# Tail of an attention walk: row sums of the last chunks as ones strips on TensorE, weight splits moved to GpSimd, six output banks

### What does this kernel compute?

```python
x = x + xattn(layernorm(x), ctx)      # 16 heads of 32, relative bias, 2048 keys per batch
x = x + retnet_and_glu(layernorm(x))  # below
x = x + moe_top1(layernorm(x))        # 8 experts, 512 -> 2048 -> 512

# xattn
q, k, v = x @ wq, ctx @ wk, ctx @ wv
weights = softmax(q @ k.T + bias)     # exp(s - max) / row sum
return (weights @ v) @ wo

# retnet_and_glu
h = rmsnorm(x) * ln1_w
q, k, v, g = h @ Wq.T, h @ Wk.T, h @ Wv.T, sigmoid(h @ Wg.T)
y = retention(q, k, v, gamma)         # here as (decay * (k q)) v on 128 x 128 blocks
y = g * group_norm(y)
x = x + y @ Wo.T
x + (silu(h2 @ gate_w.T) * (h2 @ up_w.T)) @ down_w.T   # h2 = rmsnorm(x) * ln2_w
```

### What does the change do?

From unit SUM_FROM (116: the last three chunks of the last batch) on, GpSimd adds nothing up. TensorE makes the row sums there: `sum_strips` takes sixteen products with ones straight from each unit's weights, collecting in one bank, and for the first group of units also one product with the total that GpSimd had so far. The row sums are then inverted in one instruction instead of four. GpSimd takes low parts of weights and a product with the causal mask over from VectorE; the weights' first item is loaded in four parts and split before the first job, which itself moves behind the value product; the high and the low part of the second item stand in separate steps. Behind the walk, jobs, retention steps and evictions change places, and the products with Wo go to six banks (4, 6, 0, 1, 2, 3) instead of two.

```diff
 TAIL_JOBS = 4 * G
-SPLIT_AT = {LAST_T - 1: [(0, c) for c in range(DC)]}
-SPLIT_AT |= {LAST_T + t0 + c // 2: [(i, c), (i, c + 1)] for i, t0 in ((1, 2), (2, 6), (3, 8)) for c in (0, 2)}
+SPLIT_AT = {LAST_T + t0 + c // 2: [(i, c), (i, c + 1)] for i, t0 in ((1, 1), (2, 5), (3, 8)) for c in (0, 2)}
+SUM_FROM = LAST * C * G + G
+OUT_BANKS = (4, 6, 0, 1, 2, 3, 4, 6)
...
+    u = min(u, SUM_FROM - 1)
     return ST * (u + 1) - sum(1 for w in range(u + 1) if w // G % C == 0)
...
-        item_raw = [x_res[:, 0:4], x_res[:, 0:4], x_res[:, 0:4], late, z[:, 0:4], z[:, 4:8], z[:, 4:8]]
+        item_raw = [None, x_res[:, 0:4], x_res[:, 0:4], late, z[:, 0:4], z[:, 4:8], z[:, 4:8]]
+        first_raw = [x_res[:, 0], x_res[:, 1], x_res[:, 2], q[:, 2].rearrange("p g t -> p (g t)")]
         item_w = [(w_hi[:, s], w_lo[:, s]) if s < 2 else (ctx_hi[:, 0], ctx_lo[:, 0]) for _, s in ITEMS]
...
                         sp.dma_start(rate_tmp[:, 0:H], env["gamma"].unsqueeze(0).broadcast_to([P, H])).then_inc(const_in, 16)
+                    if t == LAST_T:
+                        sp.wait_ge(item_lo, DC)
+                        load_item(1)
                     if a in ((5, 6) if b == 0 else (2, 3)) and b < B:
...
                         load_x(0, PARTS[0])
-                    if t in (TURN_STEP + 1, TURN_STEP + 3):
+                    if t == TURN_STEP:
+                        sp.wait_ge(st_mm, (LAST - 1) * C * H)
+                        sp.dma_start(first_raw[HALF - 1], env["Wk"].rearrange("(c p) n -> p c n", p=P)[:, HALF - 1]
+                                     ).then_inc(rk_in[1], 16)
+                    if TURN_STEP < t < TURN_STEP + HALF:
                         c = t - TURN_STEP - 1
-                        sp.wait_ge(turned, B + c + 2)
-                        sp.dma_start(x_res[:, c:c + 2], env["Wk"].rearrange("(c p) n -> p c n", p=P)[:, c:c + 2]
-                                     ).then_inc(rk_in[c // 2], 16)
+                        sp.wait_ge(turned, B + c + 1)
+                        sp.dma_start(first_raw[c], env["Wk"].rearrange("(c p) n -> p c n", p=P)[:, c]
+                                     ).then_inc(rk_in[c % 2], 16)
                     if t == LAST_T + 1:
-                        sp.wait_ge(item_lo, DC)
-                        load_item(1)
                         sp.wait_ge(ctx_lo_done, B * C * DC)
...
                         first_shift(i // (C * G) * G + i % (C * G))
-                    if 0 <= t - LAG < LAST_T:
+                    if 0 <= t - LAG < SUM_FROM:
                         add_up(t - LAG)
+                    if t == LAST_T - 1:
+                        pool.wait_ge(item_lo, 2)
+                        item_low(0, 2)
+                pool.wait_ge(item_lo, 2 * DC)
+                item_low(2)
+                item_low(3)
+                pool.wait_ge(decay_exp, 3)
+                pool.tensor_tensor(decay[:], decay[:], causal.unsqueeze(1).broadcast_to([P, H, T]), ALU.mult
+                                   ).then_inc(decay_step, 1)
                 item_low(4)
...
                         high_part(n + 1, g)
+                    if t == LAST_T:
+                        keep_shift((B - 1) * G + G - 2)
                     if 0 <= t - LAG < LAST_T:
                         exponent(t - LAG)
                     if t < LAST_T:
                         keep_k(t)
                     elif t - LAST_T < TAIL_JOBS:
                         keep_job(t - LAST_T)
+                    if t == LAST_T - 1:
+                        item_high(0, 0)
+                        item_high(0, 1)
                     if t in TURN_AT:
                         high_h(TURN_AT[t])
                     i = t - SHIFT_STEP
-                    if i >= 0 and i % (C * G) < G and i // (C * G) < B:
+                    if i >= 0 and i % (C * G) < G and i // (C * G) < B and t != LAST_T:
                         keep_shift(i // (C * G) * G + i % (C * G))
+                    if t == LAST_T - 1:
+                        item_high(0, 2)
+                        item_high(0, 3)
                     if 0 <= t - Q_STEP < B:
...
                 keep_job(16)
+                for c in range(DC):
+                    item_high(4, c)
                 keep_job(17)
                 keep_y(0)
                 roots(2)
-                for c in range(DC):
-                    item_high(4, c)
                 keep_job(18)
                 keep_y(1)
                 high_h(LAST)
+                keep_job(19)
                 keep_y(2)
-                keep_job(19)
+                keep_job(20)
                 keep_y(3)
                 for c in range(DC):
                     item_high(5, c)
+                keep_job(21)
+                keep_job(22)
                 act.activation(gT[0], gT[0], ACT.Sigmoid).then_inc(gate_done, 1)
-                for n in range(20, 24):
-                    keep_job(n)
+                keep_job(23)
+                keep_job(24)
                 norm_roots(0)
-                for n in range(24, 28):
+                for n in range(25, 28):
                     keep_job(n)
...
                         dve.wait_ge(wo_mm, b)
-                    src = misc[:, g * T:(g + 1) * T] if b < LAST else bank[g][:, 0:T]
-                    dve.reciprocal(aT[:, g, :], src).then_inc(rinv_done, 1)
+                    dve.reciprocal(aT[:, g, :], misc[:, g * T:(g + 1) * T]).then_inc(rinv_done, 1)
...
                             normal(b)
-                    for i, c in SPLIT_AT.get(t, ()):
-                        item_low(i, c)
+                    for i, c in SPLIT_AT.get(t - 1, ()):
+                        if i == 1:
+                            dve.wait_ge(item_lo, DC)
+                            item_low(i, c)
                     if 0 <= t - MOMENT_STEP2 < HALF - 1:
                         moment(HALF + t - MOMENT_STEP2)
                     if t == ROOT_STEP2 + 1:
                         scales(1)
+                    if t == ROOT_STEP2 + 2:
                         dve.wait_ge(front, FRONT_SCALES[1])
-                    if 0 <= t - ROOT_STEP2 - 1 < HALF - 1:
-                        normal(HALF + t - ROOT_STEP2 - 1)
+                        dve.wait_ge(item_lo, 4 * DC)
+                    if 0 <= t - ROOT_STEP2 - 2 < HALF - 1:
+                        normal(HALF + t - ROOT_STEP2 - 2)
                     if t in (DECAY_STEP, DECAY_STEP + 1):
...
                             dc.then_inc(decay_step, 1)
-                    if t == DECAY_STEP + 3:
-                        dve.wait_ge(decay_exp, 3)
-                        dve.tensor_tensor(decay[:], decay[:], causal.unsqueeze(1).broadcast_to([P, H, T]), ALU.mult
-                                          ).then_inc(decay_step, 1)
-                for g in range(G):
-                    invert(LAST * G + g)
+                dve.wait_ge(total_mm, G * B)
+                dve.wait_ge(wo_mm, LAST)
+                dve.reciprocal(aT[:], misc[:].rearrange("p (g t) -> p g t", g=G)).then_inc(rinv_done, G)
                 divide(LAST)
...
                 normal(LAST)
+                low_h(LAST)
+                weigh(2)
                 pair_stats(0)
-                weigh(2)
-                low_h(LAST)
                 pair_stats(1)
...
                 gate(4)
+                keep(1)
+                gate_lo(4)
                 gate(5)
-                gate_lo(4)
-                keep(1)
+                keep(2)
+                gate_lo(5)
                 gate(6)
-                gate_lo(5)
-                keep(2)
+                keep(3)
+                gate_lo(6)
                 gate(7)
-                gate_lo(6)
-                keep(3)
                 gate_lo(7)
...
                     pe.wait_ge(add_step, adds_done(C * G * (b + 1) - G + g))
-                    if b == LAST:
-                        if g == 0:
-                            pe.wait_ge(shifted, HG * LAST_T)
-                            pe.wait_ge(h_lo_done, LAST)
-                    elif g:
+                    if g:
                         pe.wait_ge(shift_out, (b + 1) * G + g)
                     elif b:
                         pe.wait_ge(x_done, b)
                     else:
                         pe.wait_ge(shift_out, G)
-                    dst = misc[:, g * T:(g + 1) * T] if b < LAST else bank[g][:, 0:T]
                     for j in range(HG):
-                        mm = pe.matmul(dst[j * DH:(j + 1) * DH, :], ones[:], total[:, g, j, :], start=True, stop=True)
+                        mm = pe.matmul(misc[j * DH:(j + 1) * DH, g * T:(g + 1) * T], ones[:], total[:, g, j, :],
+                                       start=True, stop=True)
                     mm.then_inc(total_mm, 1)
+
+                def sum_strips(u):
+
+                    m, g = divmod(u, G)
+                    pe.wait_ge(exp_done, 2 * (u + 1))
+                    if u == SUM_FROM:
+                        pe.wait_ge(x_done, LAST)
+                    if u < SUM_FROM + G:
```

(64 more changed lines are left out.)

### What does the profiler show before the change?

One profiled execution on the slowest core, in us unless ns is written; L12 is line 12 of the kernel. 1 busy time (PEld: TensorE's weight loads), 2 busy tenths in 40 slices (PEclk: granted clock), 3 DMA queues, 4 the chain that ended last, 5 costly groups with the idle time before them and its releaser, 6 DMA issues. The chain is left out here.

```text
span 1946.7 us, 40378 instructions
## 1 busy us (share of the span) xinstructions
PE 1872.8 (96%) x16872; PEld 1430.1 (73%) x16872; DVE 1129.4 (58%) x2135; ACT 812.7 (42%) x1350; POOL 941.9 (48%) x735
## 2 busy tenths in 40 slices
PE   7999999999999999999999999878979999899998
PEld 6777777677677677677677676656757788799997
DVE  4436557556556656656656667576564353555555
ACT  3234434344344344344334344344434241366654
POOL 2116677677678677668677666566620000100003
PEclk9999999999999999999999999889989999899999
DMA  6122122121121121112212220311022202799994
GB/s 213 55 89 75 34 77 72 39 77 62 49 82 61 50 77 51 60 56 72 65 50 66 66 72 23 107 35 45 23 85 89 97 1 91 272 409 369 364 364 150
DMA packets 110230, 204.12 MB, mean 105 GB/s; under 512 B 9792, under 2 KB 47472, under 8 KB 104944
## 3 DMA queue, kind: packets, MB, share of 16 engines
q1 hardware_dynamic: 108784, 197.53, 29.3%
q0 software_dynamic: 1280, 4.20, 0.6%
HBM read 187.52 MB, written 14.18 MB: 104 GB/s over the span
## 5 line engine op out<-in xcount | busy, mean ns | idle before, releaser
L419 POOL TENSOR_TENSOR arena<-arena,probT 128x512 f32<-128x512 f32 x448 | 579.8, 1294 | 258.3 <-ACT probT L498 230.0
L710 DVE TENSOR_REDUCE negm<-bank 128x1 f32<-128x512 f32 x512 | 327.0, 686 | 179.6 <-PE bank L1037 175.2
L691 DVE TENSOR_TENSOR probT<-bank,arena 128x512 f32<-128x512 f32 (+1 forms) x512 | 291.5, 616 | 201.7 <-PE bank L1049 200.4
L498 ACT ACTIVATE probT<-probT 128x1024 f32<-128x1024 f32 x256 | 271.0, 1059 | 257.5 <-DVE probT L691 244.7
L492 ACT ACTIVATE arena<-bank 128x512 f32<-128x512 f32 x128 | 76.4, 597 | 464.0 <-PE bank L1010 464.0
L395 POOL TENSOR_TENSOR h_lo<-ctx_raw,h_hi 128x512 fp32r<-128x512 f32 x124 | 160.6, 1295 | 172.7 <-ACT h_hi L475 168.2
L1067 PEld LDWEIGHTS bank<-probT,arena 128*32 128x32 f32 x4096 | 104.1, 109 | 91.3 <-ACT probT L498 85.7
L1049 PEld LDWEIGHTS bank<-q,k 32*128 32x128 f32 x4096 | 126.8, 187 | 54.7 <-issue 44.1
L1010 PE MATMUL bank<-h_hi,w_hi 128*128 128x512 f32 x512 | 152.7, 420 | 11.4 <-ACT h_hi L475 11.4
L1049 PE MATMUL bank<-q,k 32*128 32x128 f32 x4096 | 151.1, 284 | 8.7 <-DVE probT L691 8.0
L1010 PE MATMUL bank<-w_hi,h_hi 128*128 128x512 f32 x512 | 152.3, 419 | 0.0
(11 more groups left out here) (269 smaller groups left out, 2870.6 us busy)
## 6 DMA issues: line engine op xcount, KB each, us to landing
arena<-w SPq DMA_DIRECT2D x10, 4096.0 KB, 14.7
w_sb<-w SPq DMA_DIRECT2D x40, 1024.0 KB, 7.7
x_res<-bias_table SPq DMA_DIRECT2D x64, 512.0 KB, 4.9
ctx_raw<-ctxT SPq DMA_DIRECT2D x124, 256.0 KB, 3.1
slots<-arena SPq DMA_DIRECT2D x17, 256.0 KB, 3.0
arena<-down SPq DMA_DIRECT2D x11, 256.0 KB, 2.6
b_sb<-b SPq DMA_DIRECT2D x10, 256.0 KB, 6.7
arena<-slots SPq DMA_DIRECT2D x10, 256.0 KB, 5.9
```

The lines of the kernel that those rows point to most:

```text
L419: pool.tensor_tensor(total[:, g], total[:, g], part, ALU.add).then_inc(add_step, 1)
L498: act.activation(pT[:, u % 2, j:j + 2], pT[:, u % 2, j:j + 2], ACT.Exp).then_inc(exp_done, 1)
L691: dve.tensor_tensor(pT[:, u % 2, j, i0:], sc[:, i0:], shift[:, g, j].unsqueeze(1).broadcast_to([P, ST - i0, T]), ALU.add).then_inc(shifted, 1)
L710: dve.tensor_reduce(negm[:, c, h:h + 1], sc[:], AX.X, ALU.max, negate=True).then_inc(max_done, 1)
```

### How long did it take before?

| what | value |
|---|---|
| time, median of 3 runs | 1944.57 us (1943.42 to 1947.36) |
| profiled execution, its own time | 1948.82 us |
| its span | 1946.7 us |
| TensorE busy | 1872.8 us (96%) |
| weight load busy | 1430.1 us (73%) |
| VectorE busy | 1129.4 us (58%) |
| GpSimd busy | 941.9 us (48%) |
| ScalarE busy | 812.7 us (42%) |
| granted TensorE clock, whole span | 0.984 |
| TensorE busy, 1180 to 1210 us | 29.42 of 30 us |
| TensorE busy, 1270 to 1300 us | 22.25 of 30 us, granted clock 0.89 |
| TensorE busy, 1300 to 1330 us | 23.67 of 30 us, granted clock 0.89 |

### Did it help?

New time over old: 0.9878, so faster.

The changed kernel takes 1922.36 us (median of 4 runs, 1921.44 to 1922.52) where the kernel before, run beside it, takes 1945.96 us (1943.42 to 1948.65). The ratio is 0.9878, 95% interval 0.986 to 0.9895: 23.6 us less. 1929 us was predicted, with a range of 1920 to 1940.

The account below looks back on a forecast made before the run. TensorE, held up by waits and slow clock in the walk's tail, could regain 35 us; three quarters, 26, less 12 for strips gives 14, plus one or two from the mixer's end: 1929 us, range 1920 to 1940.

Parts of the forecast that it names:

- What bounds the tail: Last sixteen walk steps: TensorE busiest but held up, waiting 11.4 us for low parts, 8.0 for shifted scores, 3.9 for a bank.
- The shifted scores' 8.0 us: Walk's tail: TensorE waits 8.0 us because VectorE may not overwrite weight buffers before GpSimd's adds, 11.54 us per two units.
- The low parts' 11.4 us: Walk's tail: three TensorE waits for new weights' low parts, 11.4 us, recoverable by an early first split and GpSimd taking most others.
- The clock's 12 us: After long TensorE waits: lower clock, first product group 2.07 us instead of 1.20, about 2.5 us lost at each of five places.
- The strips' cost, 12 us: Added on TensorE: twelve units of sixteen strip matmuls, each unit costing 1.0 us like a value product's, 12 us in all.
- Three quarters of 35 us: Share expected back of 11.4 + 8.0 + 3.9 + 12 us of waits and slow clock: 26 us, before the added matmuls' cost.
- The smoother end of the mixer, one or two microseconds beside the bank wait: Mixer's end: running more smoothly gains one or two us on top of the 14 us net.
- The strongest way to be slower: Waits merely move to late scores, exponentials or gated operands: under 10 us back against 12 us added, about 1948 us; chance 0.05.

### Why was the prediction right, and what it had wrong?

The kernel gained 23.6 us (1945.96 to 1922.36 us, ratio 0.9878, 0.986 to 0.9895), where 1929 us, some 16 us less than before, was forecast. The main cause: TensorE, which bounds the tail of the walk, did not work less but stopped waiting and stopped running at the slow clock, a granted 0.50. In the last sixteen steps it had been idle 24.6 of 124.8 us at a granted clock of 0.89; after the change it is idle 2.9 of 103.8 us at 1.00. The gain has four parts, found by taking the change back in steps and reading, in each trace, when the next phase starts:

| step back | next phase starts | part |
|---|---|---|
| changed kernel | 1419.10 us | |
| splits of the third and fourth weight back on VectorE, a step behind the high parts | 1418.94 us | 0 |
| low parts of three weights again in the same step as their high parts | 1424.94 us | 6.0 us |
| first weight again loaded late and split just ahead of its job | 1431.42 us | 6.5 us |
| old order behind the walk, two output banks | 1437.92 us | 6.5 us |
| row sums back on GpSimd (the kernel before) | 1447.14 us | 9.2 us |

The medians of the runs go the same way: 1922.36, 1921.82, 1928.28, 1934.07, 1940.12 us, and 1945.96 to 1951.22 us for the kernel before. By them the middle three parts are 6.5, 5.8 and 6.1 us. The last is the least certain: 5.8 to 11.1 us, by which median of the kernel before is taken. For the same reason the traces add up to 28.0 us where the medians beside each other give 23.6: the traced execution of the kernel before took 1948.82 us. The parts are known to some two microseconds; the waits in the traces show where they lie.

**What bounds the tail.** The prediction said that TensorE is held up there by three kinds of waits: 11.4 us for low parts of weights, 8.0 us for shifted scores and, at the output, 3.9 us for a bank. Right: all three are gone after the change.

**The shifted scores' 8.0 us.** The prediction laid them to GpSimd: VectorE may not overwrite a buffer of weights before GpSimd's adds have read it. GpSimd has a part in them: with the adds of the last three chunks left out and no strips in their place they fell to 3.0 us, with strips to 1.5 us. But the path that was named is not the one that the trace shows, and this step of the prediction fails. In the tail of the kernel before VectorE waited for an add once, 1.2 us, and TensorE waited at most 0.3 us behind it; until 1314 us GpSimd itself stood waiting for exponentials ahead of most units, 1.9 to 5.7 us at a time. Ahead of TensorE's longest wait for the scores, VectorE was waiting for ScalarE and then working slowly. A row of TensorE and three of VectorE:

```profile
1304.67 2.09 PE L1049 MATMUL bank<-q,k 32*128 32x128 f32 x32 [5.23 <-DVE probT L691]
```

```profile
1297.70 3.46 DVE L772 TENSOR_TENSOR w_lo<-arena,w_hi 128x512 fp32r<-128x512 f32 x2 [3.93 <-ACT w_hi L554]
1301.09 1.65 DVE L929 TENSOR_SCALAR arena<-ctx_raw,r_small 128x128 f32<-128x128 f32 x8
1302.65 2.47 DVE L691 TENSOR_TENSOR probT<-bank,arena 128x512 f32<-128x512 f32 x4
```

The two low parts were held up 3.93 us by a high part that came late, then took 3.46 us beside GpSimd's adds; with the strips alone the same two take 1.29 us and TensorE's wait there is 1.51 us. So the adds cost time by slowing VectorE, which the prediction did not tell. Two low parts on VectorE take 2.85 us and eight decay products 5.75 us while GpSimd adds; beside an idle GpSimd they take 1.28 and 1.65 us. Not every instruction is stretched: the scores' shift takes 2.48 us for four at 1265.72 us, beside the adds, and 2.47 us at 1302.65 us, where GpSimd is idle. Why the adds slow the one and not the other, no run here shows. That the forecast counted these 8.0 us as won is thus in part luck: the change takes the adds away, by whichever path they cost time.

**The low parts' 11.4 us.** The prediction took the early split and the move of splits to GpSimd together as the cure, without a mechanism. That moving splits to GpSimd matters is its other reading that failed: with those of the third and fourth weight back on VectorE the time is 1921.82 us, the same. What matters is how long ahead of a low part, in steps, ScalarE is given its high part. In the kernel before, both stood in the same step; in ScalarE's program the high part comes only behind this step's exponentials and the eviction of this step's job. Ahead of the first of these low parts the exponentials ended at 1239.1 us and the eviction at 1239.6 us, then ScalarE waited 2.02 us for the weight's load and began the high part at 1241.62 us. VectorE waited for high parts 17.7 us in six places, with the shifted scores of the next unit behind in its program. In the kernel before, a row of TensorE's timeline (the turned scores of a unit) and two of VectorE's:

```profile
1239.06 1.17 PE L1049 MATMUL bank<-q,k 32*128 32x128 f32 x32
```

```profile
1242.28 3.24 DVE L772 TENSOR_TENSOR w_lo<-x_res,w_hi 128x512 fp32r<-128x512 f32 x2 [4.26 <-ACT w_hi L554]
1245.44 0.41 DVE L690 TENSOR_TENSOR probT<-bank,x_res 128x256 f32<-128x256 f32 x1
```

The scores were ready at 1240.2 us and were shifted from 1245.44 us on, 5.2 us late. With a step between high and low part, the waits of VectorE for high parts are gone and 6.0 us with them. That VectorE did not take the scores first shows in the 4.26 us of idle time above: for the last two of them, from 1240.2 to 1242.28 us, it ran nothing while scores that were ready stood behind the split in its program.

**The clock's 12 us.** The prediction added 12 us for products at the slow clock behind five long waits. The trace of the kernel before shows it at all five, and the size is near. The extra time is against the same products at a granted clock of 1.00 (a job's first group 1.20 us, its three groups 2.9 us; a scores group 1.17 us):

| wait of TensorE | products behind it from | granted clock 0.50 | first group | extra |
|---|---|---|---|---|
| low part, 3.52 us | 1218.54 us | 1218 to 1224 us | 2.08 us | 2.7 us |
| low part, 3.91 us | 1252.88 us | 1252 to 1258 us | 2.07 us | 2.5 us |
| low part, 3.98 us | 1281.30 us | 1279 to 1285.5 us | 2.08 us | 2.1 us |
| shifted scores, 5.23 us | 1304.67 us | 1303 to 1309.5 us | 2.09 us | 2.3 us |
| bank, 3.38 us | 1427.65 us | 1429.5 to 1432.5 us | 1.16 us, the third 1.91 us | 1.7 us |

That is 11.3 us together. Behind the bank wait the clock fell only when products had run for over a microsecond. A sixth place the prediction did not count: behind 1.69 us of waiting for low parts of the layer's input (and 1.21 us for exponentials shortly before), at 1340.27 us, the first group took 1.92 us, at a granted clock of 0.50 from 1340.5 to 1343.5 us. In the kernel after, the clock is granted at 1.00 throughout the tail, behind its longest wait (2.05 us, to 1224.75 us) too; so no length of wait at which the clock falls can be read from these traces. A wait of 3.9 us costs about 6.5 us here, and the slow clock had to be counted with the waits.

**The strips' cost, 12 us.** Too high: a unit of strips takes 0.87 us, not the 1.0 us of a value product, 10.4 us in all. With the strips' products left out of the kernel that has only the strips, it was 7.0 us faster by its median (1933.1 against 1940.12 us), 7.7 us by the traces, since part of them had filled waits.

**Three quarters of 35 us.** The prediction took waits and slow clock together as 35 us and let three quarters of it come back, 26 us. This was the term that was mis-sized. The gain of 23.6 us and the strips' 10.4 us make 34.0 us given back, nearly all of it; the tail of the walk alone gave back 21.0 us net, so over 31 us.

**The smoother end of the mixer, one or two microseconds beside the bank wait.** Low. The order behind the walk and the six banks together are worth 6.5 us. Of this, the longer wait for a bank was 3.4 us with slow clock behind it (one group of products there took 1.91 us instead of 1.07, at a granted clock of 0.50), and 2.4 us came back as waits for low parts of gated values; a wait of 2.0 us for decayed scores fell to 0.6, and one of 1.4 us ahead of a job came. Banks and order were not tried apart.

**The strongest way to be slower** was that the waits merely move. Some did: 2.6 us for maxima (0.6 us before) and 2.4 us for gated values. None is over 2.1 us, and the granted clock is 1.00 around them (1214.80 to 1318.60 and 1400 to 1418 us).

### What carries over to other kernels?

When an engine is given an instruction whose input another engine makes late in the same step, put a step between the two, by giving the input earlier or the instruction later, here worth 6.0 us: what counted was not the instruction's 0.6 us but everything that stood behind it in the engine's program, scores shifted 5.2 us late. Price a wait of the tensor engine with the slow clock seen behind it in the trace, here 2.5 us at a granted 0.50 on top of 3.9 us. Before moving work away, look at what the waiting engine's own feeder was doing: here VectorE waited for GpSimd's adds 1.2 us and for ScalarE's high parts 17.7 us, and the 48 adds taken off GpSimd left two of the three waits for splits as they were. Spare idle time on a bounding engine made added products there cheaper than their own time, 7 to 8 us here for 10.4 us of products.

### What did the hardware show that was not expected?

- GpSimd's adds stretch some of VectorE's instructions to more than twice their time: two splits from 1.28 to 2.85 us, eight decay products of 128x128 from 1.65 to 5.75 us. In the kernel before itself, eight decay products take 1.65 us at 1301.09 us, where GpSimd is idle, and 4.73 us at 1305.77 us, where it adds. The scores' shift, which reads PSUM and one SBUF operand, takes 2.48 us for four beside the adds (1265.72 us) and 2.47 us beside an idle GpSimd (1302.65 us).
- The kernel before scatters by 9.6 us between runs (1943.4 to 1953.1 us), with granted clocks of 0.982 to 0.986 over the span beside the experiments; the kernel after, and the one with the last splits on VectorE, by 1.1 us, at 0.991 to 0.993. The five kernels with some of the waits back scatter by 3.3 to 7.5 us. That the waits and the slow clock behind them make a kernel less steady would fit, but was not tried.
